# Order of TensorE's work in one step of two narrow attentions: near scores ahead of the first turned scores, output product ahead of the third

### Which function is being tuned?

```python
# layer 0: head dim 8, ALiBi bias
scores = jnp.einsum('bhqd,bhkd->bhqk', q, k) * scale
scores = scores + _alibi_bias_causal(l, scores.dtype)[None]
attn = jax.nn.softmax(scores, axis=-1)
out = jnp.einsum('bhqk,bhkd->bhqd', attn, v)
return jnp.einsum('bld,ed->ble', out, Wo) + bo
...
# layer 2: head dim 8 complex, that is 16
scores = (jnp.einsum('bhnd,bhmd->bhnm', q_r, k_r) + jnp.einsum('bhnd,bhmd->bhnm', q_i, k_i)) / jnp.sqrt(jnp.float32(hd))
scores = jnp.where(causal[None, None], scores, -jnp.inf)
probs = jax.nn.softmax(scores, axis=-1)
```

### Which lines change?

In the second step of each batch (s == 1) TensorE's order changes. Before, it was turned scores 0, near, turned 1, far, turned 2, output product. After, it is near, turned 0, far, turned 1, output product, turned 2. The other three steps and the other engines keep their order, and no instruction is added or taken away. It applies to both narrow attentions, 32 batches each.

```diff
             for n in SLOTS:
                 i, s, m = n // 4, n % 4, n - LAG
+                if live_quad(n) and s == 1:
+                    scores_near(n)
                 if live_quad(m):
                     scores_t(m, 0)
-                if live_quad(n):
+                if live_quad(n) and s != 1:
                     scores_near(n)
-                if live_quad(m):
+                if live_quad(m) and s != 1:
                     scores_t(m, 1)
                 if live_quad(n):
                     scores_far(n)
+                if live_quad(m) and s == 1:
+                    scores_t(m, 1)
+                if s == 1 and live_batch(i - 4):
+                    project_out(i - 4)
                 if live_quad(m):
                     scores_t(m, 2)
-                if s == 1 and live_batch(i - 4):
-                    project_out(i - 4)
                 if s == 2 and live_batch(i + 2):
```

### What did one profiled run look like?

One profiled execution on the slowest core, in us unless ns is written; L12 is line 12 of the kernel. 1 busy time (PEld: TensorE's weight loads), 2 busy tenths in 40 slices (PEclk: granted clock), 3 DMA queues, 4 the chain that ended last, 5 costly groups with the idle time before them and its releaser, 6 DMA issues. The chain is left out here.

```text
span 4435.8 us, 83697 instructions
## 1 busy us (share of the span) xinstructions
PE 3972.4 (90%) x29915; PEld 3038.5 (68%) x30073; DVE 2534.8 (57%) x4316; ACT 2409.9 (54%) x5300; POOL 1229.5 (28%) x1307
## 2 busy tenths in 40 slices
PE   5999976999999999967899995999979999999968
PEld 4666633777777777634677773788858888888844
DVE  4666644555555555543555564554444677777756
ACT  3555543666666666555355554455444555555534
POOL 2222200433343333300233331000004555555400
PEclk9999987999999999988899997999988999999989
DMA  3444400000000000000677772000000000000000
GB/s 123 120 120 122 106 9 29 1 2 1 1 2 1 2 1 2 1 10 19 168 179 178 176 183 65 1 1 1 1 22 1 1 1 1 2 1 1 1 6 38
DMA packets 201335, 188.84 MB, mean 43 GB/s; under 512 B 37641, under 2 KB 196952, under 8 KB 200298
## 3 DMA queue, kind: packets, MB, share of 16 engines
q1 hardware_dynamic: 197728, 178.34, 15.7%
q10 hardware_dynamic: 3216, 5.25, 0.3%
HBM read 104.71 MB, written 63.96 MB: 38 GB/s over the span
## 5 line engine op out<-in xcount | busy, mean ns | idle before, releaser
L445 ACT ACTIVATE l1a_probs<-l1a_scores,l1a_top 128x128 f32<-128x128 f32 (+1 forms) x1024 | 423.6, 428 | 6.0 <-DVE l1a_top L488 5.9
L1942 ACT ACTIVATE l2a_pt<-l2a_s_t 128x512 f32<-128x512 f32 x384 | 229.4, 603 | 278.3 <-PE l2a_s_t L1815 278.2
L1942 ACT ACTIVATE l0a_pt<-l0a_s_t 128x512 f32<-128x512 f32 x384 | 229.8, 600 | 221.6 <-PE l0a_s_t L1815 220.1
L541 POOL TENSOR_TENSOR l1a_probs<-l1a_probs,l1a_inv 128x256 f32<-128x256 f32 x256 | 156.8, 613 | 684.2 <-DVE l1a_inv L494 684.2
L437 ACT ACTIVATE l1a_qk<-l1a_b_p 128x512 f32<-128x512 f32 x256 | 152.9, 597 | 305.6 <-PE l1a_b_p L356 305.6
L1574 POOL TENSOR_TENSOR l3a_raw<-l3a_raw,l3a_rms 128x1024 f32<-128x1024 f32 x64 | 184.7, 2905 | 392.3 <-DVE l3a_rms L1457 392.3
L2093 POOL TENSOR_SCALAR_AFFINE_SELECT l2a_pt<-l2a_pt 128x512 f32<-128x512 f32 x256 | 163.2, 638 | 377.9 <-ACT l2a_pt L1942 377.8
L543 POOL TENSOR_TENSOR l1a_probs<-l1a_probs,l1a_inv 128x512 f32<-128x512 f32 x256 | 266.1, 1040 | 0.0
L1569 POOL TENSOR_TENSOR l3a_sq<-l3a_raw 128x1024 f32<-128x1024 f32 x128 | 239.5, 1890 | 6.4 <-ACT l3a_raw L1382 6.4
L389 PE MATMUL l1a_scores<-l1a_qk 64*128 64x128 f32 (+1 forms) x2048 | 237.8, 351 | 0.0
L404 PE MATMUL l1a_b_o<-l1a_probs_t,l1a_vb 128*64 128x256 f32 (+1 forms) x2048 | 223.0, 338 | 4.0 <-DVE l1a_ot L507 3.4
(11 more groups left out here) (366 smaller groups left out, 10559.6 us busy)
## 6 DMA issues: line engine op xcount, KB each, us to landing
l2a_dqk<-l2a_qk SPq DMA_DIRECT2D x64, 512.0 KB, 4.1
l2a_qz<-l2a_dqk SPq DMA_DIRECT2D x192, 128.0 KB, 3.5
l2a_kz<-l2a_dqk SPq DMA_DIRECT2D x96, 256.0 KB, 4.4
l0a_qz<-l0a_dq SPq DMA_DIRECT2D x128, 96.0 KB
l0a_kz<-l0a_dk SPq DMA_DIRECT2D x32, 384.0 KB
l0a_dq<-l0a_qk SPq DMA_DIRECT2D x32, 256.0 KB, 2.4
l0a_dk<-l0a_qk SPq DMA_DIRECT2D x32, 256.0 KB, 2.7
l2a_o_c<-l2a_o_raw SPq DMA_DIRECT2D x128, 64.0 KB, 2.4
```

Of the source, the lines that this page charges most:

```text
L445: last = nc.scalar.activation(probs[n % KEPT][:, hh, cols], scores[n % 2][:, hh * BANK + cols.start:hh * BANK + cols.stop], ACT.Exp, bias= ...
L541: nc.gpsimd.tensor_tensor(kept[:, :, 0:HALF], kept[:, :, 0:HALF], scale[:, 0, :].unsqueeze(2).to_broadcast([P, 2, HALF]), ALU.mult)
L1942: nc.scalar.activation(pt[m % PT][:, u, :, :], s_t[n % 2][:, :].rearrange("p (h t) -> p h t", h=4), ACT.Exp, scale=a.scale).then_inc(exp_r ...
```

### How fast was the old version?

| | |
|---|---|
| measured time, median of 3 | 4412.73 us (4411.74 to 4416.19) |
| profiled execution | 4437.58 us, span 4435.8 us |
| TensorE busy | 3972.4 us (90%) |
| VectorE / ScalarE / GpSimd busy | 2534.8 (57%) / 2409.9 (54%) / 1229.5 us (28%) |
| granted TensorE clock, mean | 0.949 |
| first attention, 250 to 350 us | TensorE busy 94.26 us, clock 0.98, DMA share 0.45 |
| third layer's attention, 2350 to 2450 us | TensorE busy 94.05 us, clock 0.95, DMA share 0.74 |

### Faster or slower?

Change in run time: -0.51%.

The changed kernel takes 4396.3 us (median of 20 runs, 4385.0 to 4406.4). The kernel before, run beside it, takes 4416.9 us (20 runs, 4395.2 to 4437.7). The ratio is 0.9949, with a 95% interval of 0.9936 to 0.9961: 0.5% faster, some 22 us by the ratio. The runs lie closer together too, within 21.3 us and not 42.5 us, though 31 and 17 later runs of the kernel before lie within 29.7 and 37.5 us.

A forecast was written before the change was run, and what follows sets the result against it. TensorE was taken to set the time in both narrow attentions, busy over nine tenths of each stretch. The sum was 4412.7 - 16 (first attention) - 2 (third layer's) = 4395 us, range 4381 to 4409 us.

The forecast's parts named there:

- The first attention, 16 us forecast: First attention, second steps: near scores fill most of TensorE's 19.8 us wait for the row of maxima; 16 us off.
- about 1 us: Near scores moved into the wait: 0.39 us for the mask product plus most of 0.75 us for four heads.
- The third layer's attention, 2 us forecast: Wait for maxima 6.6 us; time won comes back before the next first step's query and key loads; 2 us off.
- The added delays stay hidden: First turned scores and three 0.60 us exponentials come about 1 us later; value products stand one 3.8 us step later.
- The way to a slower kernel that the forecast named: Later exponentials and maxima delay the third step, 0.6 us in each of 64 batches: about 4433 us; slower by over 0.2%: 0.06.

The follow-up runs named there:

- the first trace: Profiled execution of the kernel before, unchanged; it took 4437.58 us, at the top of that kernel's 20 runs.

### Why was the prediction right, and where it was not?

**The main cause.** The near scores now stand in TensorE's wait for the row of maxima. Moving them alone gave a ratio of 0.9953 (0.9936 to 0.9970) against 0.9949 (0.9936 to 0.9961) for the whole change. Moving the far scores and the output product alone gave 0.9986 (0.9970 to 1.0001). That the room they fill is a wait, throwaway products put in the same place show: 0.88 us of them in each of 31 batches, 27 us together, made the kernel only 12 us slower. The near scores were ready all along: in every such second step of the first trace VectorE had read the near tile at least 1.2 us before the turned scores began, and still the near scores stood behind them. The Trainium skill, the page "PSUM — Partial Sum Buffer", section "Engine vs sequencer instructions", says that matrix products start and complete in program order; the traces agree, since no near scores ran ahead of the waiting turned scores.

**The time: right.** 4395 us were forecast and 4396.3 us measured. It is part luck, as the shares of the two attentions below show too: the forecast began at 4412.7 us for the kernel before, which in 20 runs is 4416.9 us, and took off 18 us where the ratio says about 22.

**The first attention, 16 us forecast: near, on a base of one kind of execution.** The change in this attention alone gave 0.9974 (0.9960 to 0.9989), about 11.5 us. The forecast took the wait of 19.8 us from one trace, an execution at the slow end of its runs. A second trace of the same kernel shows 7.7 us there, in 23 waits of at most 0.5 us. The difference is late landings. In the first trace eight of the 32 transfers of maxima take 3.7 to 4.3 us from issue to landing, and the waits behind them 1.3 to 2.0 us; in the second none takes over 2.9 us. In three traces with the near scores in front the same eight batches land late again, at 3.4 to 4.3 us. There the waits of up to 0.5 us behind the other landings are all but gone, and those behind the late ones are down to 0.3 to 1.2 us, so the sum of the wait is 5.3 to 7.1 us.

The stretch from first to last near product took 499.0 us in the first trace, 477.4 us in the second and 479.4 us with the change in the other attention alone, and 471.6, 471.8 and 471.2 us with the near scores in front. Against the execution that shares its late landings the new order wins some 27 us, against the two without them 6.9 us on average, though it carries late landings itself. The 11.5 us timed lie between. That the new order takes most of the cost out of late landings may be why its runs lie closer together; how often the old order meets them was not measured.

**The size of the filling work, "about 1 us": too high.** The forecast added 0.39 us for the mask product to most of 0.75 us for the heads, but the two overlap (they start at 306.86 and 306.90 us in the batch it read). From the mask product to the next turned scores, start to start, it is 0.6 us. It was enough for the usual wait; of the longer ones 5.3 us in 9 places are left.

**The third layer's attention, 2 us forecast: the step that failed.** The forecast said that time won in the second step of a batch comes back in front of the next first step, where TensorE waits for queries and keys. It does not come back. With the whole change that wait is 41.3 us, with the change in this attention alone 41.8 us, and in the two traces of the unchanged kernel 42.0 and 42.9 us. The wait for the maxima falls from 6.6 us, or 11.8 us in the second of them, to 2.1 and 2.8 us. The stretch of near scores is 559.7 and 559.1 us with the whole change here and 567.3, 573.7, 563.7 and 565.7 us in four traces with the old order, some 8 us less on average. With the near scores alone in front it is 565.8 us in one trace, so which of the moves shortens it here is not shown. Timed alone the change there gave 0.9984 (0.9966 to 1.0003), about 7 us, which by itself is not told apart from nothing, nor from the 2 us forecast; but the whole change is 9.2 us faster in median than the change in the first attention alone (4396.3 against 4405.5 us), and the two parts, 11.5 and 7 us, add up to most of the 22 us. The likely reason, argued and not tested: the loads are not on a clock of their own. SyncE issues them after the store of projections that TensorE made, and after a reciprocal that VectorE takes behind the maxima of the second step's near scores. When TensorE comes earlier, so do they. SyncE's wait for that reciprocal was 83.3 and 87.1 us in two traces of the unchanged kernel, 71.4 us with the change in this attention alone, and after the whole change (waits of SyncE's queue: total us, times, longest us):

```profile
SPq L2166 <- DVE l2a_inv L2044: 73.2, 30, 4.5
```

With the near scores alone in front, where the stretch was not shorter either, it is 83.7 us. So this row is a hint and no proof. The forecast read a wait on a load as a limit of DMA, and did not ask what starts the load. As timed, the two attentions differ from the forecast on opposite sides, about 11.5 us instead of 16 us in the first and about 7 us instead of 2 us here, and that the sum comes out close is luck.

**The added delays stay hidden: right.** The forecast held that the first turned scores, and the exponentials behind them, come later in their step without a stall in the third. TensorE's waits for the exponentials are 2.2 and 2.5 us in the two attentions after, against 2.7 and 2.7 us before, so nothing was added. The way to a slower kernel that the forecast named did not show.

### What carries over to other kernels?

When an engine waits inside its own fixed order for something that a DMA brings, look for work of the same step that is already ready, and put it in front of the wait; it need only be about as long as the usual wait, and it also takes the edge off late landings. Before a wait on a load is called the limit that will take a gain back, find out what issues the load: if it starts from the waiting engine's own earlier work, it may move forward with it, as it seems to have done here. And one trace of one execution is a poor base for a term of a few microseconds: compare its time with the median of the runs first.

### What did the runs show that was not expected?

The same small DMA, 16 KB from ScalarE's queue, takes 2.83 us from issue to use in one execution and 4.05 us in another of the same kernel, and the first attention's stretch varies from 477.4 to 499.0 us. The late landings come in a set: in four of the eight traces of this case, of four kernels, the same eight of the first attention's 32 batches are late. The cause of the 1.2 us was not tested.

TensorE's lower clock level appeared in the slow execution behind long waits of TensorE for this DMA. Five of the waits ended at 115.8, 194.8, 290.1, 368.8 and 447.6 us, after 1.6 to 2.0 us each, and the clock fell within 2 us of each end. The trace of before, by stretches (columns as above, the clock stands before the DMA share):

```profile
117.00:121.00 4.00, 4.00 (x27) 2.46 (x26) 2.32 (x4) 1.19 (x2) 0.74 (x1) 0.57 0.28 80
195.00:200.00 5.00, 5.00 (x33) 3.31 (x32) 2.32 (x4) 1.79 (x3) 0.74 (x1) 0.66 0.25 66
280.00:291.00 11.00, 9.13 (x92) 6.48 (x93) 6.25 (x9) 5.57 (x12) 3.17 (x5) 1.00 0.45 121
291.00:295.00 4.00, 4.00 (x22) 2.68 (x25) 2.32 (x4) 1.46 (x3) 0.73 (x1) 0.57 0.24 70
295.00:300.00 5.00, 5.00 (x56) 3.63 (x48) 2.22 (x3) 2.42 (x5) 1.27 (x2) 1.00 0.59 142
370.00:374.00 4.00, 4.00 (x27) 2.62 (x26) 2.32 (x4) 1.19 (x2) 0.73 (x1) 0.57 0.28 82
448.00:452.00 4.00, 4.00 (x17) 3.05 (x16) 2.32 (x4) 1.57 (x3) 0.74 (x1) 0.57 0.14 38
```

A mean of 0.57 over 4 us is mostly the level of 1.2 GHz, with 2.4 GHz before and behind it. Not every long wait has a drop behind it: the one that ended at 273.6 us has none. The Trainium skill, the page "TensorE: Matmul & The Clock Gate", Part 1, says that "the default state is throttled, and activity releases the throttle"; this trace agrees in that each of the five drops came behind idle time. So a late landing may cost more than the wait itself: the stretch was 21.6 us longer than in the second trace of the same kernel, while TensorE's wait for the maxima was 20.9 - 7.7 = 13.2 us longer, which leaves some 8 us. The five drops come to about that, by an estimate from the rows: the lost share of the clock, 1 - 0.57 over 4 us or 1 - 0.66 over 5 us, is 1.7 us each, 8.6 us together. With the near scores in front the same batches land late, TensorE waits at most 1.2 us for them, and the clock from 77 us to the end of the stretch is 1.00 in all three traces. So in these traces the drops went together with the long waits; that the one causes the other is not shown.

The slow start of the first attention is another matter. The trace of before has the lower level until 76.5 us, but the second trace has it too, though its clock row for 60 to 180 us reads 1.00. The far scores' mask products show it by their length (timeline; first the trace of before, then the second trace):

```profile
71.85 0.65 PE L1837 MATMUL l0a_s_far<-const_mask_q,const_ident_b 128*128 128x256 bf16 x2
77.71 0.39 PE L1837 MATMUL l0a_s_far<-const_mask_q,const_ident_b 128*128 128x256 bf16 x2
...
67.68 0.65 PE L1837 MATMUL l0a_s_far<-const_mask_q,const_ident_b 128*128 128x256 bf16 x2
71.70 0.40 PE L1837 MATMUL l0a_s_far<-const_mask_q,const_ident_b 128*128 128x256 bf16 x2
```

A clock of 1.00 in a row is worth a look at the length of one product in it.
